# A sandwich block on one core: router logits by linearity, one statistics pass fewer, and the shared expert out of the routed loop

## The chip, the cores and the metric

One core of a Trainium2 chip runs the whole program. The metric is the device time of one execution in microseconds (us), taken over several runs of which the median counts. The engines are TensorE (PE; its weight loads are shown as PEld), VectorE (DVE), ScalarE (ACT), GpSimd (POOL) and SyncE (SP, which only issues DMAs here). Each engine works through its own list of instructions in order; semaphores order the engines against each other.

## The reference

The input x is 2 x 512 tokens of 256 features. Everything is float32.

- First half: x1 = x + LN(att(LN(x))). The attention is linear: with h the normalised rows (with a gain and a bias), q, k and v are linear in h; weights exp(q Wqa + b) divided by their running sum along the tokens give a pooled query (a running sum), mixed keys are pooled query times k, a second exponential and running sum gives pooled keys, and the result is pooled keys times v.
- Second half: out = x1 + LN(ffn(LN(x1))). The ffn is a mixture of experts: logits = xn Wr^T + bias with xn = LN(x1) and 16 experts; a softmax, the two best experts of each token, their weights normalised to one. Each expert is (silu(xn Wg) * (xn Wu)) Wd with 128 inner features. A 17th expert of the same shape, the shared one, is added for every token.
- LN is a layer norm over the 256 features without gain or bias, (x - mean) / sqrt(var + 1e-5).

## The kernel before, in words

Tokens are kept as 8 tiles of 128 rows (x_tok, rows), four for each of the two batches; for the attention they are turned so that features lie on the partitions (h_feat and its like, two chunks of 128 features). PSUM's eight banks are shared out by hand, and every engine's order of work is written out by hand: there is one block of code for each engine, and helpers such as project, turn, gate_up, down (TensorE), roots, hi, silu, act_turned (ScalarE), refine, lo, gated, y_even (VectorE) are called there in the order in which the engine issues them.

**Attention.** Per batch: statistics and norm of x, transposes (L323), a linear map with a gain and a bias, the projections (L333, L342, L352), exponentials on ScalarE, running sums on VectorE (L809, L821, L840). In the gaps the expert weights are brought in by SP, 256 KB for one expert, and split in two parts, w_hi by ScalarE (L605) and w_lo by GpSimd (L1078), so that a product of nearly float32 precision is the sum of three (high times high, high times low, low times high). Seventeen experts are split so, the shared one first.

**Second norm, x1, third norm.** values() (L847) writes the attention's output by features; eight transposes per batch (L405) turn it back into PSUM. VectorE takes statistics per token (L856, L766), ScalarE a root as the exponential of half a logarithm (L574, L576), VectorE refines it by one step (refine, L774 to L778), ScalarE writes the normalised rows (L584), GpSimd (one tile: VectorE, L861) adds them to x_tok, which is now x1. VectorE takes the statistics of x1 (L868), the same root and refinement follow, and ScalarE (L592) and VectorE (L783) write the normalised rows, xn. All of this is done for batch 0 and batch 1 one behind the other. SP stores xn in DRAM (normed, L296).

**Router.** The tokens pass TensorE as the first four "pairs" (two tiles of 128 tokens each) of the expert machinery: turn (L429) transposes the rows, hi (ScalarE, L639) and lo (VectorE, L873) split them; logits (L483) multiplies by the split router weights r_hi and r_lo with experts on the partitions, ScalarE adds the bias (L597), and logits_by_token (L490) turns the result back. VectorE then chooses the two best experts (L942 to L954). TensorE counts the ranks (L513 to L519), VectorE makes slots of them: each expert gets whole tiles of 128 slots, 32 tiles in all. One-hot tables (tile_hot; tile_lo on ScalarE, L708; tile_hi on GpSimd, L1114; pos_hot on VectorE, L980) and 16 small products (L530) turn that into the list of tokens, token_of (L987).

**Experts.** The first four pairs are the shared expert's: their gate/up products (L442), Silu (L646), gating (L880), transposes (L452), copies (L654) and down products (L463) are strewn between the router's steps; y_shared takes their results (L663, L889). They are pairs 0 to 3; two of their down products and a transpose fall into the first two steps of the routed loop. Pairs 4 to 19 are the routed tiles: GpSimd gathers each tile's rows by an indirect DMA (L1124), four pairs ahead at most; TensorE transposes them, and a step of the loop is gate_up(p), down(p-2), turn_act(p-1), turn(p+2). Results go to DRAM (y_slots, L301).

**End.** GpSimd gathers each token's two results (L1133), VectorE adds them with their gates to y_shared (L1027, L1035), and a last norm and the addition of x1 follow in three groups of tiles (refine; L739; add_x1, L263).

TensorE also runs products that nobody reads, keep_warm (L373), in places where it would wait. The code that the change touches follows.

Of the kernel before, what the change touches and what calls it, by code (L numbers as in the profile page):

```python
# [26 lines left out]
P = 128  # L27
# [4 lines left out]
def block_kernel(nc, x, attn_w, misc, expert_w, out):  # L32
# [12 lines left out]
    SP_PAIRS = NJ // 2  # L45
    PAIRS = SP_PAIRS + TILES // 2
# [3 lines left out]
    WARM_START, WARM_ROUTER, WARM_UP, WARM_TOKENS, WARM_GATHER, WARM_GATHERED = 13, 7, 9, 11, 4, 5  # L50
# [3 lines left out]
    X1_DVE = JB - 1  # L54
    XN_DVE = (1, 2)
    POOL_GROUP = 1
    ROUND = 1.5 * 2.0 ** 23
    assert (TILES % 2, NJ % 2, (PAIRS - SP_PAIRS) % RING, SP_PAIRS % RING) == (0, 0, 0, 0)
# [4 lines left out]
    with ExitStack() as ctx:  # L63
# [18 lines left out]
        col = sb("col", [P, NCOL * C + C * E + 1])  # L82
# [11 lines left out]
        w_hi = sb("w_hi", [P, NX, C * GU], F32R)  # L94
        w_lo = sb("w_lo", [P, NX, C * GU], F32R)
        w_down = sb("w_down", [P, NX, D])
        r_hi = sb("r_hi", [P, C, E], F32R)
        r_lo = sb("r_lo", [P, C, E], F32R)
# [9 lines left out]
        silu_t = w_attn[:, 1].rearrange("p c (t i) -> p c t i", t=2)  # L108
        total = s_feat[:].rearrange("p c (j d) -> p (c j) d", d=D)
        result = e_feat[:].rearrange("p c (j d) -> p (c j) d", d=D)  # L110
        logits_t = m_feat[0:E, 0]
# [15 lines left out]
        ln_t = sb("ln_t", [P, 4, 7, NJ])  # L127
        router = p_feat[:].rearrange("p c t -> p (c t)")
# [26 lines left out]
        r_bias = col[0:E, NCOL * C + C * E:]  # L155
# [21 lines left out]
        r_split, logits_t_psum, logits_t_ready = sem("r_split"), sem("logits_t_psum"), sem("logits_t_ready")  # L177
        w_lo_pool, w_lo_dve = sem("w_lo_pool"), sem("w_lo_dve")
        bias_ready = sem("bias_ready")
        aT_psum, att_ready, x1_ready, xn_ready = sem("aT_psum"), sem("att_ready"), sem("x1_ready"), sem("xn_ready")  # L180
        x1_dve = sem("x1_dve")
        xn_dve = sem("xn_dve")
# [16 lines left out]
        plan = [(n % STAGES, POOL) for n in range(NX)]  # L199
        N_DVE = sum(who == DVE for _, who in plan)  # L200

        def expert_at(n):
            return (n - 1) % NX
# [5 lines left out]
        def taken_by(who):  # L209
            return [n for n in range(NX) if plan[n][1] == who]  # L210
# [15 lines left out]
        QUERY_PAIR, KEY_PAIR, VALUE_PAIR = [0, 1], [3, 3], [1, 3]  # L226

# [4 lines left out]
        def routed_steps(engine, before, body, after):  # L232
# [8 lines left out]
            for p in after:  # L241
                body(p)

        FIRST = SP_PAIRS

# [7 lines left out]
                      ((N_IN, 0), (N_IN, 1), (N_ATT, 0), (N_ATT, 1), (N_FFN, 0), (N_FFN, 1))]  # L253
        norm_order += [(N_OUT, a) for a in OUT_GROUPS]
# [14 lines left out]
        def _(sp):  # L269
# [14 lines left out]
            for n in range(NX):  # L284
# [4 lines left out]
                sp.dma_start(stages[stage], expert_w[:, expert_at(n), 0:C * GU]).then_inc(stage_in[stage], 16)  # L289
                if n == 2:  # L290
                    sp.dma_start(w_attn[:, 3:5], attn_w[:, 4:6]).then_inc(wrest_in, 16)
            sp.dma_start(w_down[:], expert_w[:, :, C * GU:]).then_inc(down_in, 16)
            for b in range(B):
                sp.wait_ge(xn_ready, (b + 1) * JB // 2)
                sp.wait_ge(xn_dve, (b + 1) * JB // 2)
                sp.dma_start(tok_tiles(normed, b * JB, JB), rows[:, b * JB:(b + 1) * JB]).then_inc(normed_out, 16)  # L296
# [17 lines left out]
        def _(pe):  # L314
# [67 lines left out]
            project_as_ready(w_fold, h_feat, hT_ready, 1, 0, qa_psum)  # L382
            transposed(2, 1)
            pe.wait_ge(wq_in, 16)
            project(w_attn[:, WQ], h_feat, hT_ready, QUERY_PAIR[0], 0, q_psum)
            project(w_attn[:, WK], h_feat, hT_ready, KEY_PAIR[0], 0, k_psum)
# [22 lines left out]

            att_transposed(0, 0)  # L410
            att_transposed(1, 2)

# [4 lines left out]
            def turn(p, i=0):  # L417

                u, par = p % RING, p % 2
                if p < SP_PAIRS:  # L420
                    pe.wait_ge(xn_dve if p in XN_DVE else xn_ready, (p // 2 + 1) * JB // 2)
                else:
                    pe.wait_ge(xt_in[u], 32 * ((p - FIRST) // RING + 1) + i * (32 // RING))
                if p >= 2:
                    pe.wait_ge(lo_done, i + p - 1)
                for t in tiles(p):
                    for c in range(C):
                        src = rows[:, 2 * p + t, c * P:(c + 1) * P] if p < SP_PAIRS else x_tiles[:, u, t, c * P:(c + 1) * P]
                        last = pe.transpose(bank[2 + par][:, (t * C + c) * P:(t * C + c + 1) * P], src, ident[:])  # L429
# [42 lines left out]
            def tile_experts(p):  # L472
                if p < SP_PAIRS:
                    return E, E
# [3 lines left out]
            def logits(b):  # L478

                pe.wait_ge(lo_done, 2 * b + 2)  # L480
                parts = [(a, w, c) for c in range(C) for a, w in ((xh, r_hi), (xh, r_lo), (xl, r_hi))]
                for n, (a, w, c) in enumerate(parts):
                    last = pe.matmul(bank[6 + b][0:E, :], w[:, c, :], a[:, 2 * b:2 * b + 2, :, c, :].rearrange("e p t s -> e (p t) s"),  # L483
                                     start=n == 0, stop=n == len(parts) - 1)
                last.then_inc(logits_t_psum, 1)

            def logits_by_token(b):
                pe.wait_ge(logits_t_ready, b + 1)
                for j in range(b * JB, (b + 1) * JB):
                    last = pe.transpose(bank[0][:, j * E:(j + 1) * E], logits_t[:, j * P:(j + 1) * P], ident[0:E, 0:E])  # L490
# [684 lines left out]
```

## Time and profile before

| | before |
|---|---|
| median of 3 runs | 173.31 us (173.22 to 173.53) |
| the profiled execution | 173.38 us, its span 171.3 us |
| PE busy | 122.7 us, 72% of the span, 660 instructions |
| DVE busy | 106.3 us, 62%, 267 |
| POOL busy | 90.1 us, 53%, 101 |
| ACT busy | 78.4 us, 46%, 161 |
| mean granted TensorE clock | 0.889 |
| chain of waits, by engine | PE 55%, DVE 19%, POOL 11%, issue 6%, DMA 5%, ACT 1% |

The span runs from the first to the last instruction that the profile records; what the time has beside it lies around that. Busy times are sums over instructions, and neighbouring ones can overlap by a little. In the chain of waits every step is followed back to what released it, so its shares say what decided the end and not what was busiest.

### The profile page before, as it was taken

The numbers are of one execution on the slowest core, as the hardware profiler recorded it, in microseconds if no ns is written. First come the engines' busy times: TensorE is split into PE (matmuls) and PEld (weight loads), VectorE is DVE, ScalarE is ACT, GpSimd is POOL, SyncE is SP. The second block draws the span as 40 slices with busy tenths as digits, with TensorE's granted clock in tenths as the row PEclk, the third lists the DMA queues.
The fourth block names the chain that finished last, engine by engine and source line by source line (L and its number), as shares of the span: only waits on it lengthen the run. The fifth ranks groups of instructions, "written<-read, shape, count | busy, mean of one in ns | idle before, by whom it ended". The sixth has DMA issues, their size and how long they took to land.

```text
span 171.3 us, 2441 instructions
## 1 busy us (share of the span) xinstructions
PE 122.7 (72%) x660; PEld 84.6 (49%) x661; DVE 106.3 (62%) x267; ACT 78.4 (46%) x161; POOL 90.1 (53%) x101
## 2 busy tenths in 40 slices
PE   5999999999940599978879999999999820000000
PEld 1475444434430244866559999999899710000000
DVE  1777675999998994698515354353445331478573
ACT  2065928694905675502324554555455550013041
POOL 7202894999793800003777777777300006777650
PEclk9999999999995589999999999999999997555555
DMA  4993453265920025000244356759985351345414
GB/s 138 289 407 102 172 131 118 64 183 140 363 79 2 0 72 173 4 0 0 63 94 123 94 157 185 213 148 137 138 129 188 122 186 56 98 109 169 120 32 151
DMA packets 15242, 22.04 MB, mean 129 GB/s; under 512 B 1664, under 2 KB 11008, under 8 KB 15232
## 3 DMA queue, kind: packets, MB, share of 16 engines
q1 hardware_dynamic: 12928, 15.62, 28.0%
q0 software_dynamic: 2304, 6.29, 17.2%
q8 instruction: 5, 0.08, 0.2%
q14 instruction: 5, 0.04, 0.1%
HBM read 15.62 MB, written 6.29 MB: 128 GB/s over the span
## 4 chain that ended last, share of the span: by engine, by line
PE 55%; DVE 19%; POOL 11%; issue 6%; DMA 5%; ACT 1%; SPq 0%; DVEq 0%; POOLq 0%
PE bank L442 14%; PE bank L333 10%; PE bank L463 9%; PE bank L373 5%; PE bank L429 5%; POOL h_feat L1133 5%; POOL m_feat L1133 4%; DVE p_feat L840 3%; PE bank L452 2%; PE bank L342 2%; PE bank L352 2%; POOL s_feat L1124 2%; PE bank L483 2%; DMA m_feat<-y_slots,slot_of 2%; DVE stats L856 2%
## 5 line engine op out<-in xcount | busy, mean ns | idle before, releaser
L1124 POOL DMA_INDIRECT s_feat<-normed,token_of x32 | 30.5, 952 | 12.1 <-issue 8.8
L873 DVE TENSOR_TENSOR xl<-bank,xh 128x512 fp32r<-128x512 f32 x20 | 13.6, 689 | 24.0 <-ACT xh L639 24.0
L373 PE MATMUL bank<-ones_bf 128*128 128x512 bf16 x49 | 15.8, 482 | 8.6 <-DVE x_tok L861 6.5
L442 PE MATMUL bank<-w_hi,xh 128*128 (+1 forms) x78 | 21.8, 302 | 0.0
L333 PE MATMUL bank<-h_feat,w_attn 128*128 128x512 f32 x48 | 21.3, 592 | 0.0
L463 PE MATMUL bank<-w_down,act_rows 128*128 (+1 forms) x78 | 20.6, 387 | 0.6 <-ACT act_rows L654 0.5
L442 PE MATMUL bank<-w_lo,xh 128*128 (+1 forms) x78 | 20.2, 281 | 0.0
L1133 POOL DMA_INDIRECT h_feat<-y_slots,slot_of x8 | 7.8, 978 | 22.6 <-DMA y_slots<-p_feat 20.5
L1078 POOL TENSOR_TENSOR w_lo<-w_stage,w_hi 128x512 fp32r<-128x512 f32 x9 | 11.2, 1266 | 8.8 <-DVE rows L783 8.4
L442 PE MATMUL bank<-w_hi,xl 128*128 (+1 forms) x78 | 15.6, 282 | 0.0
L574 ACT ACTIVATE ln_t<-ln_t 128x4 f32<-128x4 f32 (+2 forms) x9 | 1.8, 204 | 29.0 <-DVE ln_t L768 29.0
L442 PEld LDWEIGHTS bank<-w_lo,xh 128*128 128x128 f32 x78 | 14.8, 190 | 0.0
L442 PEld LDWEIGHTS bank<-w_hi,xh 128*128 128x128 f32 x78 | 14.8, 189 | 0.0
L463 PEld LDWEIGHTS bank<-w_down,act_rows 128*128 128x128 f32 x78 | 13.3, 190 | 2.5 <-issue 1.2
L333 PEld LDWEIGHTS bank<-h_feat,w_attn 128*128 128x128 f32 x48 | 9.0, 190 | 11.0 <-issue 10.8
L639 ACT ACTIVATE xh<-bank 128x512 fp32r<-128x512 f32 x20 | 12.0, 598 | 5.3 <-PE bank L429 4.5
L646 ACT ACTIVATE w_attn<-bank 128x256 f32<-128x256 f32 x20 | 7.7, 383 | 14.6 <-PE bank L442 14.6
L654 ACT ACTIVATE act_rows<-bank 128x256 f32<-128x256 f32 x20 | 7.6, 382 | 13.0 <-PE bank L452 13.0
L373 PEld LDWEIGHTS bank<-ones_bf 128*128 128x128 bf16 x49 | 5.5, 118 | 15.9 <-issue 11.6
L880 DVE TENSOR_TENSOR w_attn<-w_attn,bank 128x256 f32<-128x256 f32 x20 | 8.4, 420 | 6.4 <-ACT w_attn L646 6.3
L442 PEld LDWEIGHTS bank<-w_hi,xl 128*128 128x128 f32 x78 | 12.1, 190 | 0.0
L809 DVE TENSOR_TENSOR_SCAN s_feat<-e_feat,bank 128x512 f32<-128x512 f32 x8 | 9.4, 1211 | 2.6 <-ACT e_feat L620 2.5
(146 smaller groups left out, 253.1 us busy)
## 6 DMA issues: line engine op xcount, KB each, us to landing
y_slots<-p_feat SPq DMA_DIRECT2D x16, 256.0 KB, 2.3
w_stage<-expert_w SPq DMA_DIRECT2D x9, 256.0 KB, 3.3
w_down<-expert_w SPq DMA_DIRECT2D x1, 2176.0 KB, 9.4
rows<-expert_w SPq DMA_DIRECT2D x8, 256.0 KB, 3.0
x_tok<-x SPq DMA_DIRECT2D x4, 256.0 KB, 4.1
w_attn<-attn_w SPq DMA_DIRECT2D x2, 512.0 KB, 6.6
normed<-rows SPq DMA_DIRECT2D x2, 512.0 KB, 2.9
out<-e_feat SPq DMA_DIRECT2D x2, 384.0 KB, 2.7
```

What stands on the lines that cost most here:

```text
L333: last = pe.matmul(att_bank(pair, oc)[:], w[:, ic, oc * P:(oc + 1) * P], src[:, ic, b * S:(b + 1) * S], start=ic == 0, stop=ic == C - 1)
L373: pe.matmul(unused[:], ones_bf[:], warm_rows, start=True, stop=True)
L429: last = pe.transpose(bank[2 + par][:, (t * C + c) * P:(t * C + c + 1) * P], src, ident[:])
L442: last = pe.matmul(dst, a[:, u, t, c, :], w[:, bass.ds(experts[t], 1), c * GU:(c + 1) * GU], start=n == 0, stop=n == len(parts) - 1)
L463: last = pe.matmul(dst, act_rows[:, par, t, :], w_down[:, bass.ds(experts[t], 1), :], start=True, stop=True)
L639: act.activation(xh[:, u].rearrange("p t c s -> p (t c s)"), bank[2 + par][:], ACT.Copy).then_inc(hi_done, 1)
L809: v.tensor_tensor_scan(s_feat[:, c, a], e_feat[:, c, a], score_bank(which, b, c)[:], 0.0, ALU.add, ALU.bypass).then_inc(sum_ready, 1)
L873: v.tensor_tensor(xl[:, u].rearrange("p t c s -> p (t c s)"), bank[2 + par][:], xh[:, u].rearrange("p t c s -> p (t c s)").bitcast(F32), A ...
L880: v.tensor_tensor(act_t[:, par], silu_t[:, par], bank[4 + par][:].rearrange("p (t g) -> p t g", t=2)[:, :, P:GU], ALU.mult).then_inc(act_d ...
L1078: g.tensor_tensor(w_lo[:, e], stages[plan[n][0]], w_hi[:, e].bitcast(F32), ALU.subtract).then_inc(w_lo_pool, 1)
L1124: g.indirect_dma_start(out=x_tiles[:, p % RING, t], out_offset=None, in_=normed, in_offset=bass.IndirectOffsetOnAxis(token_of[:, m:m + 1], ...
L1133: g.indirect_dma_start(out=y_choice[k][:, j], out_offset=None, in_=y_slots, in_offset=bass.IndirectOffsetOnAxis(slot_of[:, k, j:j + 1], 0) ...
```

## The change

- **Attention norm.** One norm over all eight tiles (norm_order has one entry for it), not one per batch. The normalised attention is not written: add_attention adds attention times scale to x_tok on VectorE, straight from PSUM, and leaves the mean's shift out. That shift is a constant per token; the last norm's refinement adds it back at the end.
- **Third norm.** The sum of squares of the (unshifted) x1 less its mean, which is known from the two norms before, comes from ScalarE: Square with a bias and a running sum. No statistics of x1 are taken. The roots follow once for all eight tiles, and ScalarE alone writes the rows.
- **Router.** Logits are linear, so they are taken from the attention's output (by features, already there) and from x (transposed early: x_transposed on TensorE, x_features on ScalarE), with router weights from which the mean over the features is taken (two small products with one_over_d and a subtraction, early). 32 plain float32 products give them by token; scale and bias are applied on VectorE. The split router weights and the transposes of logits go.
- **Shared expert.** Not split and not part of the pairs: its weights are loaded plain (w_shared, the last of the 17 loads), the rows of a batch are transposed (rows_turned, xn_features) and multiplied in plain float32, 512 tokens at once, with inner features on the partitions (shared_half), so that the gated result needs no transposes for shared_rows. The four copies into y_shared go to ScalarE. FIRST is 0: the routed loop has no foreign pairs in its first steps, and TensorE waits for y_shared before it.

```diff
@@ TensorE: early
+            for c in range(C):
+                last = pe.matmul(bank[7][:, 0:E], one_over_d[:], wr[:, c, :], start=c == 0, stop=c == C - 1)
+            last.then_inc(router_mean, 1)
             transposed(2, 1)
@@ TensorE: after the attention
+            def token_logits(dst, src, b):
+                for j in range(b * JB, (b + 1) * JB):
+                    for c in range(C):
+                        last = pe.matmul(dst[:, j * E:(j + 1) * E], src[:, c, j * P:(j + 1) * P], wr_centred[:, c, :],
+                                         start=c == 0, stop=c == C - 1)
+                last.then_inc(logits_psum, 1)
             att_transposed(0, 0)
+            x_transposed(0)
             att_transposed(1, 2)
+            x_transposed(1)
+            pe.wait_ge(xT_ready, C)
+            token_logits(att_logits, e_feat, 0)
+            token_logits(att_logits, e_feat, 1)
+            token_logits(x_logits, x_feat, 0)
+            pe.wait_ge(xT_ready, B * C)
+            token_logits(x_logits, x_feat, 1)
...
+            def shared_half(b, dst, part, done):
+                for c in range(C):
+                    pe.wait_ge(xnT_ready, b * C + c + 1)
+                    last = pe.matmul(bank[dst][:], w_shared[:, c * GU + part * P:c * GU + (part + 1) * P],
+                                     xn_feat[:, c, b * S:(b + 1) * S], start=c == 0, stop=c == C - 1)
+                last.then_inc(done, 1)
+            pe.wait_ge(x1_ready, JB + 2)
+            keep_warm(WARM_UP, bank[2])
+            rows_turned(0)
+            keep_warm(WARM_RANKS, bank[2])
             pe.wait_ge(chosen_ready, 1)
...
+            shared_half(0, GATE_BANK[0], 0, shared_gate)
+            shared_half(0, UP_BANK[0], 1, shared_up)
+            rows_turned(1)
+            shared_half(1, GATE_BANK[1], 0, shared_gate)
             pe.wait_ge(tile_lo_ready, 1)
             pe.wait_ge(tile_hi_ready, 1)
...
+            shared_half(1, UP_BANK[1], 1, shared_up)
             pe.wait_ge(down_in, 16)
+            shared_rows(0)
+            shared_rows(1)
+            pe.wait_ge(shared_y, NJ // 2)
             keep_warm(WARM_GATHER)
             turn(FIRST)
@@ ScalarE
+            def squares():
+                act.wait_ge(offset_ready, 1)
+                for j in range(NJ):
+                    act.wait_ge(x1_ready, j + 1)
+                    act.activation(rows[:, j], x_tok[:, j], ACT.Square, bias=minus_mean[:, j:j + 1],
+                                   accum_out=squares_sum[:, j:j + 1]).then_inc(squares_ready, 1)
...
-            split_hi(12, NX)
+            split_hi(12, E)
+            x_features(0)
+            x_features(1)
+            roots(ATT_NORM)
+            squares()
+            roots_of_squares()
+            normalise(0)
+            xn_features(0)
+            normalise(1)
+            xn_features(1)
+            shared_silu_of(0)
             act.wait_ge(tile_hot_ready, 1)
             act.activation(tile_lo, tile_hot, ACT.Copy, scale=tok_lo).then_inc(tile_lo_ready, 1)
-            act_turned(0)
-            silu(2)
-            silu(3)
...
+            shared_silu_of(1)
+            for n in range(NJ // 2):
+                shared_out(n)
             hi(FIRST)
@@ VectorE
-                    v.scalar_tensor_tensor(ln_t[:, i, 6, a], mv[:, i, a, 0], -1.0, ln_t[:, i, 5, a], ALU.mult, ALU.mult).then_inc(shift_ready, 1)
+                    chain(v.scalar_tensor_tensor(ln_t[:, i, 6, a], mv[:, i, a, 0], -1.0, ln_t[:, i, 5, a], ALU.mult, ALU.mult))
+                    v.tensor_tensor(ln_t[:, i, 6, a], ln_t[:, i, 6, a], ln_t[:, N_ATT, 6, a], ALU.add).then_inc(shift_ready, 1)
...
+            v.wait_ge(router_mean, 1)
+            v.tensor_tensor(wr_centred[:], wr, bank[7][:, 0:E].rearrange("p (o e) -> p o e", o=1).to_broadcast([P, C, E]),
+                            ALU.subtract).then_inc(router_ready, 1)
...
+            for b in range(B):
+                for half in range(2):
+                    last = att_statistics(b, half)
+            chain(last)
+            finish_statistics(ATT_NORM, 1.0, LN_EPS)
+            refine(ATT_NORM)
+            v.wait_ge(xT_psum, B)
+            add_attention(0)
+            chain(v.scalar_tensor_tensor(ln_t[:, N_ATT, 6], mv[:, N_ATT, :, 0], -1.0, ln_t[:, N_ATT, 5], ALU.mult, ALU.mult))
+            v.tensor_tensor(minus_mean, ln_t[:, N_ATT, 6], mv[:, N_IN, :, 0], ALU.subtract).then_inc(offset_ready, 1)
+            for j in range(1, NJ):
+                add_attention(j)
...
+            v.wait_ge(logits_psum, 2 * B)
+            chain(v.tensor_tensor(scaled_logits, att_logits.rearrange("p (j e) -> p j e", e=E), over_e(ln_t[:, N_ATT, 5]), ALU.mult))
+            chain(v.tensor_tensor(x1_logits, x_logits.rearrange("p (j e) -> p j e", e=E), scaled_logits, ALU.add))
+            v.wait_ge(squares_ready, NJ)
+            chain(v.tensor_scalar(ln_t[:, N_FFN, 0], squares_sum[:], 1.0 / D, LN_EPS, ALU.mult, ALU.add))
+            refine(FFN_NORM)
+            v.tensor_tensor(ln_t[:, N_FFN, 6], minus_mean, ln_t[:, N_FFN, 5], ALU.mult).then_inc(shift_ready, 1)
+            chain(v.tensor_tensor(scaled_logits, x1_logits, over_e(ln_t[:, N_FFN, 5]), ALU.mult))
+            chain(v.tensor_tensor(logits, scaled_logits, over_j(r_bias), ALU.add))
             chain(v.tensor_reduce(rs[:, 0], logits, AX_X, ALU.max))
...
-            gated(1)
+            shared_gated(0)
             v.wait_ge(token_psum, 1)
@@ GpSimd
-            for j in range(NJ):
-                if j == X1_DVE:
-                    continue
-                g.wait_ge(att_ready, j + 1)
-                g.tensor_tensor(x_tok[:, j], rows[:, j, 0:D], x_tok[:, j], ALU.add).then_inc(x1_ready, 1)
```

## Rows read from the trace of the kernel before

**Rows 1.** Chain of waits, in order of time: start us, us, what.
```profile
15.70 13.73 PE bank L333 x32
...
69.77 0.30 DVE w_attn L942
...
81.71 1.17 POOL s_feat L1124
...
85.72 2.69 DMA s_feat<-normed,token_of
...
90.54 0.91 PE bank L463 x4
...
93.57 1.04 PE bank L463 x4
94.61 0.22 PE bank L452 x2
94.83 0.44 PE bank L429 x4
95.26 1.44 PE bank L442 x12
```

**Rows 2.** Timeline, router to gather: start us, us, engine line, shapes, [idle before].
```profile
69.28 1.28 ACT L646 ACT_TABLE_LOAD   x1
...
73.33 0.29 DVE L954 TENSOR_TENSOR chosen<-p_feat 128x128 bf16<-128x128 f32 x1
...
74.36 0.17 DVE L962 TENSOR_SCALAR w_attn<-bank 128x16 f32<-128x16 f32 x1
...
77.39 0.72 ACT L708 ACTIVATE w_stage<-e_feat,idx_f 128x512 bf16<-128x512 f32 x1 [4.18 <-DVE e_feat L974]
77.47 2.14 DVE L980 TENSOR_TENSOR w_stage<-pos_nos,pos_of 128x1024 bf16<-128x1024 bf16 x2
77.50 1.57 POOL L1114 TENSOR_TENSOR w_stage<-e_feat,idx_f 128x512 bf16<-128x512 f32 x1 [17.52 <-DVE e_feat L974]
...
79.17 1.20 PE L530 MATMUL bank<-w_stage 128*128 128x64 bf16 x16 [0.48 <-issue]
...
84.47 0.95 POOL L1124 DMA_INDIRECT s_feat<-normed,token_of  x1 [0.30 <-issue]
```

**Rows 3.** Timeline of the start: TensorE's smallest float32 products.
```profile
10.28 0.95 PE L365 MATMUL bank<-col,w_attn 128*128 128x1 f32 x8
```

**Rows 4.** Timeline of the two norms, 49 to 62 us.
```profile
49.77 1.42 DVE L856 BATCH_NORM_STATS2 stats<-bank 128x6 f32<-128x256 f32 x4
49.91 1.09 PE L405 MATMUL bank<-ident,e_feat 128*128 128x128 f32 x8 [2.14 <-DVE e_feat L847]
...
51.63 0.17 DVE L768 TENSOR_SCALAR ln_t<-mv 128x4 f32<-128x4 f32 x1
...
52.38 0.14 DVE L774 TENSOR_TENSOR ln_t<-ln_t 128x4 f32<-128x4 f32 x1
...
52.95 0.16 DVE L778 SCALAR_TENSOR_TENSOR ln_t<-mv,ln_t 128x4 f32<-128x4 f32 x1
...
53.82 0.38 DVE L766 BATCH_NORM_AGGREGATE mv<-stats 128x2 f32<-128x6 f32 x4
...
56.39 1.93 ACT L584 ACTIVATE rows<-bank,ln_t 128x256 f32<-128x256 f32 x4 [0.40 <-DVE ln_t L778]
...
60.42 1.09 ACT L592 ACTIVATE rows<-x_tok,ln_t 128x256 f32<-128x256 f32 x2 [1.31 <-DVE ln_t L778]
```

**Rows 5.** The page's costliest groups: busy, mean ns of one, idle before.
```profile
L639 ACT ACTIVATE xh<-bank 128x512 fp32r<-128x512 f32 x20 | 12.0, 598 | 5.3 <-PE bank L429 4.5
```

**Rows 6.** Timeline of the end: VectorE's scaled addition.
```profile
146.25 0.48 DVE L1035 SCALAR_TENSOR_TENSOR s_feat<-m_feat,gate_w,s_feat 128x256 f32<-128x256 f32 x1 [0.72 <-DMA m_feat<-y_slots,slot_of]
```

**Rows 7.** Granted TensorE clock: 40 slices of 4.28 us; one stretch (clock third from last).
```profile
PEclk9999999999995589999999999999999997555555
...
51.00:52.00 1.00, 0.00 (x0) 0.00 (x0) 0.93 (x7) 0.17 (x1) 0.33 (x1) 0.60 0.00 0
```

More of the change, by code:

```diff
@@ L209, in taken_by @@
         def taken_by(who):
-            return [n for n in range(NX) if plan[n][1] == who]
+            return [n for n in range(E) if plan[n][1] == who]
         def wait_stage_free(engine, n):
@@ L282, in _ @@
             sp.dma_start(w_attn[:, 1:3], attn_w[:, 2:4]).then_inc(wq_in, 16)
-            for n in range(NX):
+            for n in range(E):
                 stage = plan[n][0]
@@ L487, in logits_by_token @@
[L487 to L490, printed above, removed]
-                last.then_inc(logits_psum, 1)
-            pe.wait_ge(r_split, 2)
-            pe.wait_ge(x1_ready, JB - 1)
-            pe.wait_ge(x1_dve, 1)
-            keep_warm(WARM_UP)
-            turn(0)
-            turn(1)
-            keep_warm(WARM_ROUTER)
@@ L500, in _, with rows_turned @@
-            turn(2)
-            turn(3)
-            logits(0)
-            logits(1)
-            logits_by_token(0)
-            logits_by_token(1)
-            pe.wait_ge(x1_ready, NJ - 1)
-            pe.wait_ge(w_lo_pool, 1)
-            gate_up(0)
-            gate_up(1)
+            def rows_turned(b):
+                for j in range(JB):
+                    pe.wait_ge(xn_ready, b * JB + j + 1)
+                    for c in range(C):
+                        last = pe.transpose(bank[XNT_BANKS[b][c]][:, j * P:(j + 1) * P],
+                                            rows[:, b * JB + j, c * P:(c + 1) * P], ident[:])
+                        if j == JB - 1:
+                            last.then_inc(xnT_psum, 1)
@@ new lines, in shared_half, with shared_rows @@
+            def shared_half(b, dst, part, done):
+                for c in range(C):
+                    pe.wait_ge(xnT_ready, b * C + c + 1)
+                    last = pe.matmul(bank[dst][:], w_shared[:, c * GU + part * P:c * GU + (part + 1) * P],
+                                     xn_feat[:, c, b * S:(b + 1) * S], start=c == 0, stop=c == C - 1)
+                last.then_inc(done, 1)
+            def shared_rows(b):
+                pe.wait_ge(shared_ready, b + 1)
+                for j in range(JB):
+                    dst = bank[Y_BANKS[b * JB // 2 + j // 2]][:, (j % 2) * D:(j % 2 + 1) * D]
+                    last = pe.matmul(dst, shared_act[b][:, j * P:(j + 1) * P], w_down[:, E, :], start=True, stop=True)
+                    if j % 2:
+                        last.then_inc(shared_down, 1)
@@ new lines, in roots_of_squares, with normalise @@
+            def roots_of_squares():
+                act.wait_ge(squares_ready, NJ)
+                act.activation(ln_t[:, N_FFN, 1], squares_sum[:], ACT.Ln, bias=eps_col[:], scale=1.0 / D).then_inc(root_ln, 1)
+                act.wait_ge(root_ln, FFN_NORM)
+                act.activation(ln_t[:, N_FFN, 2], ln_t[:, N_FFN, 1], ACT.Exp, scale=-0.5).then_inc(root_ready, 1)
+            def normalise(b):
+                act.wait_ge(shift_ready, 1)
+                for j in range(b * JB, (b + 1) * JB):
+                    act.activation(rows[:, j], x_tok[:, j], ACT.Identity, bias=ln_t[:, N_FFN, 6, j:j + 1],
+                                   scale=ln_t[:, N_FFN, 5, j:j + 1]).then_inc(xn_ready, 1)
@@ new lines, in x_features, with xn_features @@
+            def x_features(b):
+                act.wait_ge(v_psum, B * C)
+                act.wait_ge(xT_psum, b + 1)
+                for c in range(C):
+                    act.activation(x_feat[:, c, b * S:(b + 1) * S], bank[XT_BANKS[b][c]][:], ACT.Copy).then_inc(xT_ready, 1)
+            def xn_features(b):
+                for c in range(C):
+                    act.wait_ge(xnT_psum, b * C + c + 1)
+                    act.activation(xn_feat[:, c, b * S:(b + 1) * S], bank[XNT_BANKS[b][c]][:], ACT.Copy).then_inc(xnT_ready, 1)
```

268 lines of the change are left out of this document (100 added, 168 removed).

## The prediction

> **What bounds the kernel now.** I read the chain of waits first, from its end backwards, then the timeline of the stretches that it names. The chain says where time is decided: TensorE's projections to about 36 us (32 products without a gap from 15.70 [rows 1]), VectorE's scans and norms to about 61, then the router, then GpSimd's first gather at 81.71 us [rows 1]. From the routed loop on TensorE sets the pace: one pair of tiles takes 1.44 + 1.04 + 0.22 + 0.44 us there (gate/up, down, two kinds of transposes [rows 1]), some 3.0 us where down takes 0.9. So three things count: when the first gather goes, how much TensorE has to do behind it before it has its steady pace, and the tail. The last step before the gather is the token list: 16 small products begin at 79.17 us, 2.54 us before the gather [rows 2, 1]. They wait for the two halves of the one-hot pos_hot (VectorE, until 79.61), for tile_lo (ScalarE, from 77.39) and for tile_hi (GpSimd, until 79.07) [rows 2]. All of it follows from the choice of experts, written at 73.33 + 0.29 = 73.62 us [rows 2]; and the first operation of the choice reads logits at 69.77 us [rows 1].
>
> All sums run on the profiled execution's clock: 173.38 us, of which the span is 171.3; the median of the runs is 173.31, so the two can be used for each other.
>
> **Start.** Two float32 products of 128x16 (the router's mean) come into TensorE's queue ahead of the second batch's transposes. Eight 128x1 products took 0.95 us [rows 3], so 0.12 us each; TensorE is the chain there, so **+0.24**. VectorE waits for them before its first scan, about half a microsecond, and behind that scan stand ScalarE's inverse and GpSimd's weights; TensorE's 32 projections, 13.73 us without a gap [rows 1], hide it, since the next batch's scores come out of these. Without that cover it costs the 0.5. Bounds: 0, if the weights' loads hide, and 0.5. VectorE's norm stage begins with the statistics at 49.77 [rows 4], in the chain at 49.85; I move it to 50.1.
>
> **Norm and logits.** Before, two norms per batch are passed to ScalarE and back, x1 is added on GpSimd, its statistics are taken anew, rows are normalised, transposed, split, multiplied, biased and transposed back: 69.77 - 49.85 = 19.9 us. After it:
> - 8 statistics at 1.42/4 = 0.355 us are 2.84 [rows 4] (the transposes of batch 1, from 49.91, stay ahead of them [rows 4]); 8 aggregates at 0.38/4 are 0.76 [rows 4]: 53.7.
> - From the variance to the roots on ScalarE and back: 52.38 - 51.63 = 0.75 [rows 4]: 54.45. Three refinement operations: 52.95 - 52.38 = 0.57 [rows 4]: 55.0. ScalarE's four new copies of the transposed x (0.598 each [rows 5]) lie ahead of its roots; the second pair begins some 2.2 us after 50.1 (16 transposes at 1.09/8) and ends at 53.5, just before the variance. That cover is thin: beyond 0.3 us, transposes that come later are paid in full.
> - The first addition (0.45; 0.48 is the record of a like one [rows 6]) and two small operations (0.4): 55.9. Here ScalarE may begin its eight squares. The seven further additions end at 59.05 and the two operations on the raw logits at 59.7. The 32 logit products take 32 x 0.12 = 3.8 us from 52.3 [rows 3], and at half clock 7.6, to 59.9: hidden either way, behind the squares.
> - Squares with a running sum are not in the trace. Below, the 128x256 row of ScalarE, 1.93/4 = 0.48 us [rows 4]; above, that and an instruction of its own that writes one column, as dear as a root operation of few columns: two of these and their hand-overs take 52.38 - 51.63 - 0.17 = 0.58 [rows 4], so 0.29 each and 0.75 or so with the square. I take 0.6, nearer the plain row: 8 x 0.6 = 4.8, so 60.7. The ends give 59.7 and 61.9.
> - Roots 0.5, refinement 0.57, shift and two 128x128 operations with their waits 0.84: 62.6.
>
> So the choice begins at 62.6 instead of 69.77 (-7.2) and is written 3.85 later, at 66.45.
>
> **From the choice to the gather.** VectorE's path is the same work: pos_hot's second half ended 79.61 - 73.62 = 5.99 after the choice, hence 72.45, tile_hi at 71.9. But a new path stands beside it. TensorE goes from the ranks (ready at 67.15, as 74.36 is to 73.62 [rows 2]) to four 128x512 float32 products for the shared expert, 13.73/32 = 0.43 each [rows 1], 1.72; then eight transposes of batch 1, 1.09 [rows 4]: 69.95. ScalarE copies two 128x512 (1.2), loads Silu's table (1.28 [rows 2]), takes Silu of 128x512 (0.65), and only then, in its queue, comes tile_lo (0.72 [rows 2]): 73.85. Before, that table load lay in the shadow of the choice. **So tile_lo, not pos_hot, is late next, by 1.4 us.** ScalarE's rows (1.09/2 each [rows 4]) start at 62.1 and are not late: batch 1 is done at 67.7, before TensorE turns to it; the two stores of normed in SP's queue follow by 68 and have the 8 us to the gather to land. The gather: 73.9 + 2.54 = 76.45, **-5.25**. Behind the token products TensorE still has 10 shared products and ScalarE four copies, to about 79; the first pair's rows are there 4.2 us after the gather begins, at 80.7 (the second pair's at 85.72 + 2.69 [rows 1], one pair's 2.5 earlier, against 81.71), so they are hidden with a little over 1 us to spare.
>
> A rule of the Trainium skill speaks against this step: "ScalarE: Activation LUTs", section "What ACT_TABLE_LOAD costs", gives a switch 1283 ns for the load and 1380 ns for a drain, 2.66 us in all. The trace shows the 1.28 us alone [rows 2]; by the page the gather would come 1.38 us later, and the time would be 168.3.
>
> **The loop.** The shared expert's pairs leave the routed loop's first two steps: two down products (0.91 and 1.04) and a transpose (0.22), 2.17 us [rows 1]. Not all of it shows, since rows arrive two gathers at a time, 0.95 + 0.30 = 1.25 us each [rows 2], 2.5 a pair. The second pair's rows came 6.7 us after the first gather (85.72 + 2.69 - 81.71 [rows 1]), so the fourth's come at 11.7: 88.15, and with its transposes (0.44) the third pair's product begins at 88.6. Before it began at 95.26 [rows 1], which moved by 5.25 is 90.0. **-1.4**; after that TensorE needs 3.0 a pair and the gathers 2.5. Bounds 0.7 and 2.17.
>
> **Tail.** One more small operation in the last refinement, 0.57/3 = 0.19 [rows 4], stands between the last statistics and the result: **+0.2**.
>
> Sum: -5.25 - 1.4 + 0.2 = -6.45 (the +0.24 of the start is in the first term): 173.38 - 6.45 = **166.9**.
>
> **Rivals.**
> - *The clock is low in the shared stage.* The granted clock fell below 1.00 in the 52nd microsecond, after TensorE had been idle for 2.14 us, had done its transposes of 49.91 and was idle again, and was full again only after 60 [rows 7, 4]. After the change TensorE has small products until 56, rests, fills for some 2 to 4 us, and works half the time to 66. For it: those gaps. Against: no such fall until the loop's end, in spite of a wait for the choice [rows 7]. At 1.2 GHz the four products and eight transposes cost 1.72 + 1.09 more: 166.9 + 2.8 = 169.7.
> - *ScalarE's path isn't late:* products and copies overlap better, or the table is loaded earlier. Then pos_hot ends last, -1.4: 165.5; with squares at 0.48, 164.5. Against: the table load stands directly ahead of the first Silu, with no idle before it [rows 2].
> - *Squares or table dearer:* 0.75 a square is +1.2, 168.1; a switch that holds ScalarE 1.4 us longer, 168.3 (the page's).
> - *The gain is lost behind the gather:* the shared products and their four copies hold TensorE past the arrival of the rows. At half clock the 1 us of slack goes and some 3 us stand over: 170 to 171.
> - *Slower:* one mechanism, the clock low from the ranks into the loop, kept down by the waits for gathers in the first two steps that the shared pairs used to fill. Ranks to token list cost 1.72 + 1.09 + 1.2 more (170.9), and each pair at half clock 3.0 more: one pair 173.9, two 176.9. It decides from the first whole pair on. Against: with the same rhythm of gathers the clock is now full [rows 7].
>
> **Numbers.** Forecast 0.45 (its own range 165.6 to 168.2); low clock in the shared stage 0.27; pos_hot last 0.12; squares or table 0.06; gain lost 0.05; slower 0.05. The ends of the squares (-1.0, +1.2) and of the loop (-0.8, +0.7) widen 166.9 to 165.1 and 168.8; the first and second rival take it to 164.4 and 171.0. A difference under 0.2%, 0.35 us, can't be told from none: faster 0.92, same 0.02, slower 0.06.
>
> **What would show it.** The first reduction of the choice at 62 to 63 us; squares near 0.6 each; a table load directly ahead of Silu with tile_lo behind it, and the token products released by tile_lo; the first gather near 76.5; products of the second and third pair released by gathered rows; a granted clock of 1.00 from 62 on. Wrong would be: a gather later than 79, a clock of 0.50 after 66, or a loop whose round is longer than 3.0.

## The result, and the profile after

The changed kernel takes 170.84 us (median of 4 runs, 170.09 to 171.59) against 173.28 before, a ratio of 0.986 with a 95% interval of 0.981 to 0.991. Timed again beside another experiment it took 170.63 us (0.981, 0.978 to 0.984). The forecast was 166.9: the direction is right, the time is inside the wide range with the rivals (164.4 to 171.0) and above the forecast's own (165.6 to 168.2), and the gain is 2.4 us instead of 6.4. The profiled execution took 170.50 us (span 168.8), 2.88 less than that of before. Ratios leave out runs that lie over 1.5% above the fastest of their kernel, so they can lie below the quotient of two medians. The four runs of the changed kernel are spread over 1.5 us, where those of before are within 0.3; but eleven runs of the kernel before, taken beside each set of experiments, spread over 0.9 to 1.2 us, so four runs say little of the spread. The six later runs of the changed kernel are spread over 3.5 us, and the four of the kernel that keeps the clock up, last but one below, over 0.6.

The chain of waits of the changed kernel, in order of time (start us, us, what), answers [rows 1]:

```profile
16.07 13.74 PE bank L341 x32
...
50.28 1.09 PE bank L418 x8
51.37 0.87 PE bank L429 x8
52.24 9.56 PE bank L437 x64
61.81 3.84 PE bank L381 x9
...
68.62 3.54 PE bank L526 x8
72.16 0.78 PE bank L517 x7
...
74.06 1.28 ACT L649
75.36 0.60 ACT w_attn L649
75.95 0.62 ACT w_stage L757
...
76.62 1.20 PE bank L566 x16
...
79.16 1.17 POOL s_feat L1158
...
88.38 3.31 DMA s_feat<-normed,token_of
...
92.39 1.42 PE bank L478 x12
```

L437 are the logit products, L381 fillers, L526 the shared expert's gate and up products, L517 the transposes of its rows, L649 Silu with its table load, L757 tile_lo, L566 the token products, L1158 the gathers, and L478 at 92.39 the gate/up product of the loop's third pair, which began at 95.26 before. The reader is to see TensorE twice where it wasn't expected: 9.56 us at L437, and 3.54 at L526. Four rows of the timeline (start, us, engine line, shapes) give the other ends:

```profile
60.18 0.30 ACT L622 ACTIVATE ln_t<-squares_sum,eps_col 128x8 f32<-128x8 f32 x1
61.84 0.29 DVE L972 TENSOR_TENSOR p_feat<-bank,ln_t 128x128 f32<-128x128 f32 x1 [3.47 <-PE bank L437]
...
64.03 0.29 DVE L980 TENSOR_REDUCE w_attn<-p_feat 128x8 f32<-128x128 f32 x1
...
67.59 0.29 DVE L992 TENSOR_TENSOR chosen<-p_feat 128x128 bf16<-128x128 f32 x1
```

The squares are done before 60.18; VectorE waits 3.47 us for the logits, not for them. And TensorE's granted clock (third number from the end of each line, by stretches of 3 us) falls while TensorE is busy without a gap:

```profile
52.00:55.00 3.00, 3.00 (x30) 3.00 (x29) 2.31 (x16) 1.50 (x4) 0.00 (x0) 1.00 0.00 0
55.00:58.00 3.00, 3.00 (x22) 3.00 (x22) 2.96 (x10) 1.89 (x8) 0.00 (x0) 0.73 0.03 8
58.00:61.00 3.00, 3.00 (x15) 3.00 (x16) 0.38 (x1) 2.66 (x12) 0.00 (x0) 0.50 0.00 0
```

30 instructions in 3 us become 15. The 0.73 of the second stretch is 1.4 us at full clock and 1.6 at half, so the small products run at 1.2 GHz from about 56.4 us; below, the instant of a fall is read in the same way from stretches of 1 us.

### The profile page after: what moved, and what is told of

The parts are those of the page before. It is cut to its first block, busy times and chain, and to the rows that moved or that the text cites. A ratio compares the mean times of both kernels' runs of the same rounds, so it can differ in the third digit from the quotient of the medians.

```text
span 168.8 us, 2416 instructions
## 1 busy us (share of the span) xinstructions
PE 127.1 (75%) x671; PEld 90.4 (54%) x672; DVE 99.4 (59%) x243; ACT 79.4 (47%) x166; POOL 84.8 (50%) x96
## 4 chain that ended last, share of the span: by engine, by line
PE 57%; POOL 13%; DVE 12%; DMA 7%; issue 6%; ACT 3%; SPq 0%; DVEq 0%; POOLq 0%
PE bank L478 11%; PE bank L341 10%; PE bank L499 8%; PE bank L437 6%; POOL h_feat L1167 5%; POOL s_feat L1158 4%; POOL m_feat L1167 4%; PE bank L464 4%; DVE p_feat L887 3%; PE bank L381 3%; PE bank L350 2%; PE bank L526 2%; PE bank L360 2%; DMA s_feat<-normed,token_of 2%; PE bank L488 2%
## 5 line engine op out<-in xcount | busy, mean ns | idle before, releaser
L1158 POOL DMA_INDIRECT s_feat<-normed,token_of x32 | 30.7, 961 | 15.2 <-issue 9.1
L478 PE MATMUL bank<-w_hi,xh 128*128 x62 | 17.5, 304 | 0.0
L499 PE MATMUL bank<-w_down,act_rows 128*128 x62 | 16.3, 387 | 0.6 <-ACT act_rows L711 0.5
L478 PE MATMUL bank<-w_lo,xh 128*128 x62 | 16.1, 282 | 0.0
L381 PE MATMUL bank<-ones_bf 128*128 128x512 bf16 x36 | 12.0, 492 | 2.8 <-POOL earlier L1095 2.1
L478 PE MATMUL bank<-w_hi,xl 128*128 x62 | 12.4, 281 | 0.0
L478 PEld LDWEIGHTS bank<-w_hi,xh 128*128 128x128 f32 x62 | 11.7, 188 | 0.2 <-issue 0.2
L478 PEld LDWEIGHTS bank<-w_lo,xh 128*128 128x128 f32 x62 | 11.7, 189 | 0.0
L499 PEld LDWEIGHTS bank<-w_down,act_rows 128*128 128x128 f32 x62 | 10.6, 189 | 2.1 <-issue 1.2
L464 PE MATMUL bank<-ident,s_feat 128*128 128x128 f32 x64 | 9.8, 275 | 1.0 <-DMA s_feat<-normed,token_of 1.0
L1117 POOL TENSOR_TENSOR w_lo<-rows,w_hi 128x512 fp32r<-128x512 f32 x8 | 10.0, 1281 | 0.9 <-ACT w_hi L662 0.9
```

The lines of the kernel that those rows point to most:

```text
L381: pe.matmul(unused[:], ones_bf[:], warm_rows, start=True, stop=True)
L478: last = pe.matmul(dst, a[:, u, t, c, :], w[:, bass.ds(experts[t], 1), c * GU:(c + 1) * GU], start=n == 0, stop=n == len(parts) - 1)
L499: last = pe.matmul(dst, act_rows[:, par, t, :], w_down[:, bass.ds(experts[t], 1), :], start=True, stop=True)
L1117: g.tensor_tensor(w_lo[:, e], stages[plan[n][0]], w_hi[:, e].bitcast(F32), ALU.subtract).then_inc(w_lo_pool, 1)
L1158: g.indirect_dma_start(out=x_tiles[:, p % RING, t], out_offset=None, in_=normed, in_offset=bass.IndirectOffsetOnAxis(token_of[:, m:m + 1], ...
```

## Experiments

The working theory (P) after reading this: one plain float32 product stands in the trace as two records, so I had given every such product half its price; and the small ones lose the clock besides. Its rival was the forecast's own reading (F), that ScalarE's path with the table load is what is late. Each time below is a median; ratios are to the kernel before, run beside it. A difference between two experiments is given by the medians and, where the ratios say otherwise, by these as well; under 1 us it is no more than the spread, and the traces have to decide.

**Silu's table early.**

```diff
             roots_of_squares()
+            act.preload_act_table_set("silu_and_others")
             normalise(0)
```

> Silu's table is loaded right after the roots of the squares, where ScalarE stood idle for 2.8 us, instead of directly ahead of the first Silu. Theory P (TensorE's plain float32 products cost twice what the prediction gave them, since one product is two records in the trace, and TensorE's shared products stand ahead of and behind the token list): tile_lo is written 1.3 us earlier, but the token products then wait for the shared products in front of them in TensorE's queue, so the first gather moves from 79.2 to about 78.2 and the time by -1.0 us, to 169.8. Rival F (the forecast: ScalarE's path alone is late): gather and time -1.3. Rival G (the time hangs on the logits and on what comes after the gather, and ScalarE's path is covered): 0, within 0.3.

169.85 us (168.76 to 170.81), ratio 0.977 (0.974 to 0.981), about 1.0 us under the changed kernel (0.8 under its later runs, whose interval this one overlaps). The time doesn't separate P from F. In its trace tile_lo is done at 76.28 and TensorE begins the token products at 76.57, at the end of the batch-1 gate products, as P had it:

```profile
65.21 0.29 DVE L981 TENSOR_REDUCE w_attn<-p_feat 128x8 f32<-128x128 f32 x1
...
74.75 1.98 PE L526 MATMUL bank<-m_feat,w_shared 128*128 128x512 f32 x4 [0.58 <-ACT m_feat L644]
75.55 0.73 ACT L758 ACTIVATE w_stage<-e_feat,idx_f 128x512 bf16<-128x512 f32 x1
76.57 1.14 PE L566 MATMUL bank<-w_stage 128*128 128x64 bf16 x16
```

So the path that the forecast named exists, and the load costs nearly what its record says: from the choice's first operation to the token products it is 11.36 us instead of 12.59. That is 1.23 less, near the 1.28 of the load's record and F's 1.3; tile_lo itself came 1.46 earlier, and the shared products in front took back the rest, which is P's mechanism at a smaller size than its forecast. The profiled execution hardly shows it in its time (170.26), because its clock fell at 55.2 us, about 1.2 earlier than in the profile of the changed kernel: the logits end at 63.0 instead of 61.8 and the choice begins 1.18 later. So the instant of the fall passes straight into the choice, and it differs from one execution to the next.

**Half of the logit products left out.**

```diff
             token_logits(att_logits, e_feat, 1)
-            token_logits(x_logits, x_feat, 0)
             pe.wait_ge(xT_ready, B * C)
-            token_logits(x_logits, x_feat, 1)
```

> The router's logits of x (16 of the 32 small products, 32 of the 64 records) are left out, the attention's are used in their place, so that other experts are chosen; the number of tiles is fixed. Theory P: the logits are done near 55.7 instead of 61.8, the choice begins when the squares (60.1) and the roots allow it, 62.3 to 62.6 instead of 64.0, and gather and time move by -1.5 us. Rival N (the norm path was as late as the logits): 0 to -0.4. Rival C (what was lost there is the clock's fall, and with still less to do TensorE falls again): choice -1.5, but shared products at half clock give it back: 0 to +1.

169.40 us (169.12 to 169.81), ratio 0.975 (0.974 to 0.977): P's 1.5 us by the medians. The choice begins at 61.98, 2.05 earlier, since now the squares end last. The clock fell here too, at 56.7, after TensorE had been idle from 55.5, and was full again at 66.9, before the shared products; that is the first half of rival C, and all it cost is half a microsecond, given back by five fillers that run at half clock and end after the choice is written:

```profile
61.98 0.29 DVE L978 TENSOR_REDUCE w_attn<-p_feat 128x8 f32<-128x128 f32 x1
...
64.06 2.34 PE L381 MATMUL bank<-ones_bf 128*128 128x512 bf16 x5
```

The gather moves by 1.55 (77.61). The profiled execution is only 0.69 shorter (169.81): with other experts chosen other rows are gathered, and behind the first gather one that takes 4.18 us to land holds up the fourth pair's product.

**Half of the shared expert's gate and up products left out.**

```diff
-                for c in range(C):
-                    pe.wait_ge(xnT_ready, b * C + c + 1)
-                    last = pe.matmul(..., start=c == 0, stop=c == C - 1)
+                    pe.wait_ge(xnT_ready, b * C + c + 1)
+                c = 0
+                pe.matmul(..., start=True, stop=True).then_inc(done, 1)
```

> The shared expert's gate and up products use the first 128 features alone: 4 of 8 products of 128x512 (8 of 16 records, 0.44 us each) are left out, two of them ahead of the second batch's transposes, one ahead of the token list, one behind it. Theory P: the token products come 1.8 us earlier, what follows them on TensorE another 0.9 to 1.0, so that the first turn of gathered rows comes at 82.2 instead of 84.6: time -2.4 us. Rival F (ScalarE's path and the gathers set it): -0.5 or less. Rival G (what comes before the choice is all of it): 0.

169.88 us (168.35 to 170.12), ratio 0.976 (0.972 to 0.980), 1.0 to 1.7 under the changed kernel. Choice to gather shrinks from 15.13 to 13.39 us (65.11 to 78.50 here), the 1.8 of theory P; of the 0.9 behind the gather it found little, 0.4 (the third pair's product begins 12.9 us after the gather, not 13.2), so P's 2.4 us were too many. F and G fall.

**Fillers in the idle time before the fall.**

```diff
+            pe.wait_ge(a_ready, C)
+            keep_warm(5, bank[2])
             x_transposed(0)
```

> Five filler products of 512 columns ahead of x's first transposes, so that TensorE has no idle 1.3 us before the second batch's attention is turned. Theory C (the clock falls at 56.5 us for the idle time before it): the clock stays at 2.4 GHz through the small logit products, these end near 59.5 instead of 61.8, the choice begins near 62.4 and the time falls by 1.5 us. Theory D (the small products themselves don't hold the clock): it falls as before, time within 0.3 us. By both, spread between runs tells which executions fell: the runs of the changed kernel lie between 170.1 and 171.6.

171.00 us (169.87 to 171.96), ratio 0.985 (0.981 to 0.989): nothing. The idle time ahead of the second batch's transposes shrank from 1.28 to 0.19 us, and the clock fell all the same, at 56.1 us:

```profile
56.00:57.00 1.00, 1.00 (x7) 1.00 (x7) 1.00 (x4) 0.87 (x3) 0.00 (x0) 0.55 0.02 8
```

So it was not the idle 1.3 us at 49 that brought it down.

**The order alone.**

```diff
+            act.activation(tile_lo, tile_hot, ACT.Copy, scale=tok_lo).then_inc(tile_lo_ready, 1)
             xn_features(1)
             shared_silu_of(0)
-            act.activation(tile_lo, tile_hot, ACT.Copy, scale=tok_lo).then_inc(tile_lo_ready, 1)
...
             rows_turned(1)
-            shared_half(1, GATE_BANK[1], 0, shared_gate)
...
             last.then_inc(token_psum, 1)
+            shared_half(1, GATE_BANK[1], 0, shared_gate)
             shared_half(1, UP_BANK[1], 1, shared_up)
...
-            shared_gated(0)
             v.wait_ge(token_psum, 1)
...
+            shared_gated(0)
             shared_gated(1)
```

> Order alone: ScalarE writes tile_lo before it copies the second batch's transposed rows and takes Silu, TensorE takes the token products before the second batch's gate and up products, VectorE takes the token list before the shared expert's gating. The token products then wait for pos_hot alone (74.0 instead of 76.6), so the gather goes near 76.5. Theory Q (after the gather the gathers' own pace sets the third pair of the loop, as in the changed kernel, where its product begins 13.2 us after the first gather, and TensorE's shared work is covered): time -2.5 us against the changed kernel, ratio to the kernel before near 0.971. Rival P (TensorE's shared work, now 7.2 us and four copies behind the token list, holds the first turn until 84.0 instead of 84.6): -0.6 us, ratio near 0.982.

168.43 us (166.52 to 169.51), ratio 0.963 (0.960 to 0.967), 2.4 under the changed kernel by the medians and 3.1 by the ratios (0.981): at least theory Q's size. In the trace the token products begin at 74.42 and the first gather at 76.97, 8.18 us after the end of the choice instead of 11.28; from the end of the choice to the third pair's product it is 21.88 us instead of 24.51. But the chain of waits runs through TensorE's shared products here, which is what the rival said:

```profile
75.62 3.52 PE bank L526 x8
79.14 3.47 PE bank L535 x16
82.63 0.61 ACT q_feat L654
83.28 1.04 PE bank L381 x4
...
90.67 1.42 PE bank L478 x12
```

**Shared work spread.**

```diff
+            act.preload_act_table_set("silu_and_others")
             normalise(0)
...
             shared_rows(0)
-            shared_rows(1)
-            pe.wait_ge(shared_y, NJ // 2)
-            keep_warm(WARM_GATHER)
             turn(FIRST)
-            keep_warm(WARM_GATHERED)
+            shared_rows(1)
...
+                if p in (FIRST, FIRST + 1):
+                    pe.wait_ge(shared_y, 2 * (p - FIRST + 1))
                 if FIRST <= p < PAIRS:
                     gate_up(p, i)
```

The cut shows what comes on top of the order alone; besides, ScalarE's last two copies move behind its first hi, and VectorE's second gating behind the choice of each tile's expert.

> As e5, and besides Silu's table is loaded early, TensorE turns the first gathered pair before the second batch's shared down products, which take the place of filler products, and it waits for the four copies only where their banks are needed. TensorE is then ready for the first routed product near 84 instead of 86.7. Theory Q: no faster than e5 beyond 0.3 us, since the rows of the fourth pair arrive 12.5 us after the first gather in both: ratio near 0.971. Rival P: faster than e5 by 1.5 to 2 us, which is then near 0.982.

167.22 us (166.33 to 169.18), ratio 0.964 (0.960 to 0.968). By time it can't be told from the one before; by the traces it takes another 1.0 us, 20.84 from the end of the choice to the third product, and the chain now goes through the gathers:

```profile
75.44 1.37 POOL s_feat L1158
...
82.10 3.16 DMA s_feat<-normed,token_of
85.31 0.66 PE bank L464 x4
85.97 1.42 PE bank L478 x12
...
88.11 1.42 PE bank L478 x12
```

So each theory held for a part: gathers and TensorE's shared work were within a microsecond of each other, and only when the second is spread do the gathers set the loop's start.

**Fillers among the small products.**

```diff
                         last = pe.matmul(dst[:, j * E:(j + 1) * E], ...)
+                    if j % 2 and j % JB != JB - 1:
+                        keep_warm(2, bank[2])
```

> As e6, with two filler products of 512 columns in the middle of each of the four groups of small logit products (8 fillers, 1.7 us at full clock). In the changed kernel the clock fell at about 56.7 us with TensorE busy without a gap since 50.3, 4.6 us of that with the small products. Theory C (small products alone don't hold the clock, fillers between them do): logits end near 61.1 instead of 61.8 to 62.8, TensorE keeps 2.4 GHz through the shared stage, runs agree within 0.5 us instead of 1.5, and the time is 0.7 to 1.5 us under e6. Rival D (the fillers are too few): the clock falls as before, the logits end 1.7 to 3 us later, and the time is as much above e6.

170.18 us (169.09 to 171.67), ratio 0.977 (0.974 to 0.981), 3.0 above the one before by the medians, 2.4 by the ratios. The rival was right: the clock fell at 55.8 us in spite of them, and the logits ended near 65.4.

```profile
55.00:56.00 1.00, 1.00 (x10) 0.85 (x9) 0.93 (x5) 0.00 (x0) 0.00 (x0) 0.89 0.00 0
56.00:57.00 1.00, 1.00 (x6) 1.00 (x7) 1.00 (x4) 0.72 (x3) 0.00 (x0) 0.50 0.11 25
```

**Logits the other way round.**

```diff
-                        last = pe.matmul(dst[:, j * E:(j + 1) * E], src[:, c, j * P:(j + 1) * P], wr_centred[:, c, :],
+                    last = pe.matmul(bank[BY_EXPERT_BANKS[n]][0:E, :], wr_centred[:, c, :], src[:, c, b * S:(b + 1) * S],
                                     start=c == 0, stop=c == C - 1)
...
+                    last = pe.transpose(dst[:, (b * JB + j) * E:(b * JB + j + 1) * E], by_expert[:, n, j * P:(j + 1) * P], ident[0:E, 0:E])
```

> As e6_spread, but the logits are formed the other way round: the router's weights (128x16) are TensorE's stationary side and 512 tokens stream past, 8 float32 products (16 records of 512 columns) instead of 32 (64 records of 16 columns); four copies (two on ScalarE, two on VectorE) and 16 transposes bring them back by token. TensorE's time is about the same at full clock, 6.9 against 7.3 us, and the logits end near 60.8. Theory C (the clock fell because of the small products; products of 512 columns hold it): granted clock 1.00 from 52 to the end of the loop, choice begins near 62.6 instead of 63 to 65, runs within 0.6 us of each other, 1 to 2 us faster than e6_spread, ratio to the kernel before 0.952 to 0.960. Rival D (it falls for another reason, as it did in the kernel before): logits end at 66 or later, slower than e6_spread by 2 us or more.

165.76 us (165.60 to 166.23), ratio 0.956 (0.953 to 0.958): 1.5 us faster than the kernel with the shared work spread, from which it differs only in the way the logits are formed (1.4 by the ratios), 4.9 faster than the changed kernel (4.4 by the ratios), and its four runs lie within 0.63 us. The chain, and the granted clock of the same stretches as above:

```profile
52.07 6.97 PE bank L439 x16
59.04 1.20 PE bank L446 x16
...
62.46 0.30 DVE w_attn L1003
...
74.47 1.37 POOL s_feat L1180
```

```profile
52.00:55.00 3.00, 3.00 (x8) 0.69 (x8) 2.31 (x16) 1.98 (x5) 0.00 (x0) 1.00 0.01 3
55.00:58.00 3.00, 3.00 (x8) 0.68 (x7) 2.97 (x10) 2.35 (x8) 0.00 (x0) 1.00 0.00 0
58.00:61.00 3.00, 3.00 (x23) 1.64 (x22) 2.14 (x6) 2.92 (x13) 0.00 (x0) 1.00 0.00 0
```

The 6.97 us are nearly what the small products would take at full clock (7.3), and the 16 transposes add 1.20; but the small products didn't have full clock and these do. The choice begins at 62.46, near the 62.6 of the forecast. The two forms differ in two things at once, 512 columns in place of 16 streamed past each set of weights, and 16 weight loads in place of 64 (these keep PEld busy for 0.69 us of the first stretch, where it was 3.00 in the changed kernel); no run separates them.

**The changed kernel again.**

> The changed kernel itself, on the chip and beside the runs of e8_by_expert, for a direct comparison and for the spread of its runs: 170.8 us (170.0 to 171.8), ratio near 0.985. By theory C its runs spread since the instant at which the clock falls differs from run to run, 55.4 to 57.5 us in the traces so far, and a microsecond of small products at half clock instead of full costs half a microsecond.

170.63 us (169.53 to 172.99), ratio 0.981 (0.978 to 0.984): its six runs are spread over 3.5 us, two of them above the 171.8 that was expected, beside those of the kernel with full clock within 0.63. The profiled one is the longest, and its clock fell earliest, at 54.9 us:

```profile
52.00:55.00 3.00, 3.00 (x30) 3.00 (x28) 2.31 (x16) 1.50 (x4) 0.00 (x0) 0.99 0.00 0
55.00:58.00 3.00, 3.00 (x16) 3.00 (x16) 2.97 (x10) 1.91 (x8) 0.00 (x0) 0.50 0.03 8
```

Five traces have the same logit products, begun at the same time: with a fall at 54.9, 55.2, 56.1, 56.4 and 57.1 us the choice begins at 65.34, 65.21, 64.34, 64.03 and 63.42, some 0.9 us later for each microsecond of an earlier fall. With this run the falls of all traces lie between 54.9 and 57.1; those known ahead of it lie between 55.2 and 57.1, not 55.4 and 57.5. Of the 2.49 us between this execution and the first profile of the changed kernel the choice has 1.31 and the way from there to the first gather 0.30; the rest was lost behind the gather.

## Why the prediction was wrong

The sum was -6.45 and the profiled executions differ by -2.88, so 3.57 us of the gain are missing. Three steps account for 3.8: the logits with the clock's fall, the shared expert's products ahead of the token list, and the gathers at the start of the loop. Term by term:

- **Start, +0.24:** 0.37 (16.07 instead of 15.70). Right in kind; two products are four records here.
- **Norm: right.** The norm stage begins at 50.14, the squares at 56.11, and one square with its read-out takes 0.49 us instead of 0.6; all eight and the roots were done by 60.7. VectorE's small operations between the norms take 0.17 us each, where two of those before took 0.61 and 0.65.
- **Logits: the step that failed first.** "The 32 logit products take 32 x 0.12 = 3.8 us ... hidden either way". The row I took, eight records in 0.95 us [rows 3], was of four products: the code's four matrix products leave eight records. The 32 products are 64 records, 7.3 us at the 3.64 us that the first 32 records took, and 9.56 with the clock's fall. By this they would have ended at 59.5 at full clock and stayed hidden, so the size alone costs nothing without the fall; "either way" failed because at half clock they are no longer hidden. The two together put the choice at 64.03 instead of 62.6, **+1.4**. Leaving half of the products out, and holding the clock, each brought it to 62.0 and 62.5.
- **From the choice to the gather: mechanism right, size wrong.** tile_lo was late next, behind transposes, copies, the table load and Silu, in that order. But the "four 128x512 float32 products, 0.43 each" cost 3.54 us, not 1.72: again a product is two records, and 13.73 us for 32 records [rows 1] are 16 products. Small gains elsewhere left **+1.3**: 11.28 us from the end of the choice to the gather instead of 10.0. The experiment with half of them took out 1.74.
- **The loop, -1.4:** 0.3. The third product begins 13.23 us after the first gather (12.15 forecast, 13.55 before). The fourth pair's rows arrive after 12.53 us, not 11.7: the first two gathers are 1.5 us apart each and the last lands after 3.31, where I had carried over 1.25 and the 2.69 of one row. **+1.1**. TensorE, with 12.7 us of shared work (gate and up 7.08, transposes 2.18 at full clock, down 3.47) instead of the 7 or so that the forecast counted, was ready only 0.33 us before that; the kernel with the order alone shows it as the bound.
- **Tail, +0.2:** the small operation is there (0.17), yet from the last addition to the end it is 4.32 us instead of 4.28, since that addition was shorter. Between the loop and the tail the gathers of the results gave back 0.3: three of them took 1.04 to 1.21 us, where before one did, and no run here explains why. Last, the recorded span got shorter by 2.5 us and the execution by 2.88; the 0.4 between them lie outside the span, where no row shows them.

Of the rivals, "the clock is low in the shared stage" was half right: it fell, but earlier, in the logits, and was full again at 66.6, before the shared products began at 68.5. The fall had been argued from gaps; TensorE had none from 50.28 on, and filling the one before that changed nothing. "The gain is lost behind the gather" was near: it became so once the token list was early. "ScalarE's path isn't late" was wrong: tile_lo released the token products. "Squares or table dearer" was wrong too, with 0.49 us a square. The drain of 1380 ns that the Trainium skill gives a table switch ("ScalarE: Activation LUTs", section "What ACT_TABLE_LOAD costs") is not seen: in the changed kernel the copy ahead of the load ends at 74.05 and the load begins at 74.06, it ends at 75.34 and Silu starts at 75.36.

## What to carry to other kernels

Before a duration is taken from a row, count the code's operations against the row's count: here one plain float32 product is two records, and both large errors were that factor. A step that is "hidden either way" has to be hidden at the lower clock with its right size, and a long run of small products like this one should be counted at that clock, or turned round so that the long side streams. And where two paths are within a microsecond, moving one shows only the difference: the order change, the spreading and the clock brought 1 to 3 us each, one after the other, and what the last two bring by themselves was not measured.

## What the runs showed of the hardware

- TensorE's clock fell from 2.4 to 1.2 GHz with the engine busy all the time in the run of 128x16 products, at an instant that differed between executions (54.9 to 57.1 us); two fillers of 512 columns after every eight or sixteen records did not hold it, and 16 records of 512 columns in place of 64 of 16 did, at nearly the same busy time (6.97 us). Whether the columns or the weight loads made the difference is open.
- ScalarE's activation with a running sum is two records, 0.49 and 0.19 us, that overlap: 0.49 us from one to the next, hardly more than the plain row's 0.48 [rows 4].
- The first gather of rows was slower than the later ones, 1.17 us in the changed kernel and 1.37 in the kernel with the shared work spread, against 0.95; the second took 1.19 in the one and 0.95 in the other. In the gathers of the results the first took 0.94, and the slow ones came late in the series.
